# Folding affine maps and biases into per-batch weights, building the butterflies in factors, and one straight line for both phases

**Trace summary.** How to read it: one execution, slowest core, us unless ns; L and a number is a source line. 1 busy time by engine, 2 the same in 40 slices (tenths; PEclk the granted TensorE clock), 3 DMA queues, 4 the chain that set the end, 5 groups by cost and what they waited for, 6 DMA issues and landing times.

```text
span 178.7 us, 2989 instructions
## 1 busy us (share of the span) xinstructions
PE 156.1 (87%) x840; PEld 109.5 (61%) x840; DVE 128.3 (72%) x401; ACT 94.2 (53%) x171; POOL 95.2 (53%) x127
## 2 busy tenths in 40 slices
PE   0679985999999159989997998999999999989992
PEld 0676443476656157657696577595757668665772
DVE  4669791989999997596579659979795968423101
ACT  3044774857643045268627374674856565567340
POOL 2339854312889900374668397759592955523000
PEclk9999999669999956999998799999999999999999
DMA  4876161000000000000000000010101010101011
GB/s 180 290 239 208 61 210 55 0 2 0 2 0 0 0 0 0 4 0 0 0 4 0 0 2 0 4 59 0 59 0 64 2 59 0 59 4 59 15 44 59
DMA packets 6945, 7.77 MB, mean 43 GB/s; under 512 B 2312, under 2 KB 4116, under 8 KB 6932
## 3 DMA queue, kind: packets, MB, share of 16 engines
q1 hardware_dynamic: 6204, 6.96, 11.7%
q10 hardware_dynamic: 728, 0.66, 1.1%
HBM read 5.51 MB, written 2.10 MB: 43 GB/s over the span
## 4 chain that ended last, share of the span: by engine, by line
PE 47%; DVE 14%; issue 11%; SPq 9%; DMA 6%; POOL 5%; ACT 4%; DVEq 1%; ACTq 0%; POOLq 0%
PE bank L1240 14%; PE bank L1225 13%; DMA act<-_L_ffn_down_weights_dram 6%; SPq L361 6%; PE bank L1206 4%; PE bank L1093 3%; DVE prod L332 3%; PE bank L1080 3%; ACT nh L660 2%; POOL rs L497 2%; PE bank L1216 2%; PE bank L1194 2%; DVE fsel L837 2%; POOL nh L476 1%; SPq L351 1%
## 5 line engine op out<-in xcount | busy, mean ns | idle before, releaser
L1240 PE MATMUL bank<-w_down_g,act 128*128 128x128 f32 x256 | 33.4, 278 | 0.7 <-ACT act L678 0.7
L1240 PEld LDWEIGHTS bank<-w_down_g,act 128*128 128x128 f32 x256 | 30.7, 192 | 4.1 <-issue 4.1
L678 ACT ACTIVATE act<-bank,b_up 128x512 f32<-128x512 f32 x32 | 21.9, 684 | 20.8 <-PE bank L1225 20.7
L1225 PE MATMUL bank<-prod,w_up 128*128 128x512 f32 x64 | 30.6, 602 | 0.0
L1080 PE MATMUL bank<-wT,hT 128*128 128x256 f32 x64 | 24.4, 465 | 0.0
L588 ACT ACTIVATE ev<-bank 128x512 f32<-128x512 f32 x16 | 9.4, 596 | 20.3 <-DVE q L851 11.5
L430 POOL TENSOR_TENSOR r<-n,scale_rep 128x512 f32<-128x512 f32 (+1 forms) x8 | 10.1, 1270 | 16.4 <-DVE n L802 13.2
L476 POOL TENSOR_TENSOR nh<-nh,gg_rep 128x512 f32<-128x512 f32 x8 | 10.2, 1271 | 14.0 <-ACT nh L660 14.0
L457 POOL TENSOR_TENSOR qk<-q,ks_rep 128x512 f32<-128x512 f32 x8 | 10.5, 1308 | 13.2 <-ACT ks_rep L634 10.9
L1225 PEld LDWEIGHTS bank<-prod,w_up 128*128 128x128 f32 x64 | 11.3, 197 | 7.9 <-issue 7.9
L1093 PE MATMUL bank<-r,kf 128*128 (+1 forms) x64 | 11.1, 330 | 5.6 <-DVE gs L856 5.6
(11 more groups left out here) (170 smaller groups left out, 304.6 us busy)
## 6 DMA issues: line engine op xcount, KB each, us to landing
x<-L_attn_input_tensor_dram SPq DMA_DIRECT2D x8, 256.0 KB, 5.0
out_dram<-x SPq DMA_DIRECT2D x8, 256.0 KB, 2.0
act<-in_L_ffn_up_weights_dram SPq DMA_DIRECT2D x1, 512.0 KB
act<-_L_ffn_down_weights_dram SPq DMA_DIRECT2D x1, 512.0 KB
wmod_s<-in_L_wmod_dram ACTq DMA_DIRECT2D x1, 384.0 KB, 4.2
act<-in_L_ffn_up_weights_dram SPq DMA_DIRECT2D x1, 256.0 KB
wexp_s<-in_L_ffn_W_exp_dram SPq DMA_DIRECT2D x1, 256.0 KB, 9.2
act<-_L_ffn_down_weights_dram SPq DMA_DIRECT2D x1, 256.0 KB
```

Of the source, the lines that this page charges most:

```text
L678: sc_e.activation(act[:, k, c, :], bank[3 + c % 3][:, :], ACT.Gelu, bias=b_up[:, c:c + 1]).then_inc(gelu_done, 1)
L1225: pe.matmul(bank[3 + c % 3][:, :], w_up[:, c * P:(c + 1) * P], h3T[:, k, :], start=True, stop=True).then_inc(up_mm, 1)
L1240: ins = pe.matmul(bank[6 + k][:, t * P:(t + 1) * P], act[:, k, c, t * P:(t + 1) * P], w_down_g[:, bass.ds(b, 1), c, :].squeeze(1), start=F ...
```

**Old kernel.**

| quantity | before |
|---|---|
| median of 3 runs | 180.41 us (179.53 to 180.68) |
| profiled execution | 180.41 us, its span 178.7 us |
| TensorE matmul (PE) busy | 156.1 us, 87% |
| VectorE (DVE) busy | 128.3 us, 72% |
| GpSimd (POOL) busy | 95.2 us, 53% |
| ScalarE (ACT) busy | 94.2 us, 53% |
| chain that ended last, by engine | PE 47%, DVE 14%, issue 11%, DMA 6%, POOL 5%, ACT 4% |

**Reference program.**

```python
    mod = (_silu(L0_c) @ L0_wmod).reshape(L0_c.shape[0], 6, 1, -1)
    sa, ca, ga, sb, cb, gb = (mod[:, 0], mod[:, 1], mod[:, 2], mod[:, 3], mod[:, 4], mod[:, 5])
    ga = (2 * (ga >= 0) - 1) * jnp.maximum(jnp.abs(ga), 0.25)
    gb = (2 * (gb >= 0) - 1) * jnp.maximum(jnp.abs(gb), 0.25)
    h = _layernorm(x, axis=-1) * (1 + ca) + sa
    x = x + ga * attn(h)
    h = _layernorm(x, axis=-1) * (1 + cb) + sb
    x = x + gb * ffn(h)
```

```python
        q, k, v = phi(x @ Wq.T + bq), phi(x @ Wk.T + bk), x @ Wv.T + bv
        kv = jnp.einsum('nshd,nshm->nhmd', k, v)
        z = 1.0 / jnp.einsum('nlhd,nhd->nlh', q, k.sum(axis=1) + EPS_ATTN)
        ctx = jnp.einsum('nlhd,nhmd,nlh->nlhm', q, kv, z).reshape(b, s, h)
        hs = ctx @ Wd.T + bd + x
        out = layernorm(hs) * gamma + beta

        h = butterfly(x @ W_exp + b_exp, up_weights)
        h = jax.nn.gelu(h + up_bias, approximate=False)
        y = butterfly(h, down_weights) @ W_con + b_con + down_bias
```

**Change tried.** The whole kernel is rewritten. The modulation and the biases of q and k go into a matrix `wp` per batch (`input_weights`), so that the transposed rows need a plain copy; the three-row bias product and the column of ones in the sums are gone, and the shift of the attention output is a term of `m_product`. Of each butterfly only the seven upper stages are multiplied together (`product`, as four 128x128 blocks instead of a 512x512 matrix); the two lowest are mixed into the weights, by VectorE for up and by GpSimd for down. The modulation rows are replicated over the partitions by a DMA through a scratch in DRAM. Normalization scales are taken per group and per normalization (`scale1`, `scale2`, `scale3`), where before one power served the two groups of a batch, or the second normalization of a group and the third of the group before it. r, x normalized and scaled, is made after the sums. All loops are unrolled, and the attention part of groups 0 to 2 stands among the first phase of the later groups. ScalarE does most of the normalizing.

The TensorE functions of the first phase, and the order of the last part:

```diff
-            def qk_product(b, k):
-                g = 2 * b + k
-                pe.wait_ge(hT_ready, g + 1)
-                for t in range(TILES):
-                    if t % 2 == 0:
-
-                        used(pe, phi_ready, 2 * (g - 2) + t // 2 + 1)
-                    o = bank[2 + 2 * k + t // 2][:, t % 2 * 256:t % 2 * 256 + 256]
-                    pe.matmul(o, ones_bf[0:3, :], bias3[:, :], start=True, stop=False)
-                    ins = pe.matmul(o, hT[:, k, t * P:(t + 1) * P], wT[:, 0:2, :], start=False, stop=True)
-                    if t % 2:
-                        ins.then_inc(qk_ready, 1)
-                g = 2 * b + k
-                pe.wait_ge(phi_ready, 2 * g + 2)
-                pe.wait_ge(r_ready, g + 1)
-                if k == 0:
-
-                    pe.wait_ge(g_saved, b + 1)
-                for t in range(TILES):
-                    ins = pe.matmul(bank[6][:, 0:D + 1], kf[:, k, t, :], r[:, bass.ds(TILES * g + t, 1), :].squeeze(1),
-                                    start=(k == 0 and t == 0), stop=(k == 1 and t == TILES - 1))
-                ins.then_inc(sums_done, 1)
-
...
+            def qk_product(g, h):
+                i, b = 2 * g + h, g // 2
+                if h == 0:
+                    pe.wait_ge(tr_out, TR[f"n{g}"] + 1)
+                    pe.wait_ge(wp_ready, b + 1)
+                used(pe, phi_done, i - 2)
+                for t in range(2):
+                    at = (2 * h + t) * P
+                    ins = pe.matmul(bank[2 + i % 3][:, t * 2 * D:(t + 1) * 2 * D], hT[:, g % 2, at:at + P],
+                                    wp[:, b, 0:2 * D], start=True, stop=True)
+                ins.then_inc(qk_mm, 1)
+
+            def sums(g):
+                b, k = g // 2, g % 2
+                pe.wait_ge(phi_done, 2 * g + 2)
+                if g == 0:
+                    pe.wait_ge(mrow_ready, 1)
+                if k == 0:
+                    used(pe, gT_ready, b)
+                for t in range(TILES):
+                    s = 4 * g + t
+                    ins = pe.matmul(bank[6][:, b * D:(b + 1) * D], n1[:, s, :], qk[:, s, D:2 * D],
+                                    start=(k == 0 and t == 0), stop=(k == 1 and t == TILES - 1))
+                ins.then_inc(sum_mm, 1)
+
+            def input_weights(b):
+                pe.wait_ge(a_ready, b + 1)
+                pe.wait_ge(wT_ready, 1)
+                used(pe, wp_ready, b)
+                pe.matmul(bank[5][:, 0:3 * D], a_mat[:, b, :], wT[:, 0:3, :], start=True, stop=True).then_inc(wp_mm, 1)
+
+            def kv_products(b):
+                pe.wait_ge(gT_ready, b + 1)
+                used(pe, kvT_ready, b)
+                used(pe, ks_ready, b)
+                used(pe, m_ready, b)
+                pe.matmul(bank[7][:, D:2 * D], ones_d[:, :], gT[:, b, :], start=True, stop=True)
+                pe.matmul(bank[7][:, 0:D], wp[:, b, 2 * D:3 * D], gT[:, b, :], start=True, stop=True).then_inc(kv_mm, 1)
+
+            def m_product(b):
+                pe.wait_ge(kvT_ready, b + 1)
+                pe.wait_ge(ks_ready, b + 1)
+                pe.wait_ge(d_ready, b + 1)
+                pe.wait_ge(wT_ready, 2)
+                used(pe, m_ready, b)
+                pe.matmul(bank[7][:, 2 * D:3 * D], ks_rep[:, b, :], d_mat[:, b, :], start=True, stop=False)
+                pe.matmul(bank[7][:, 2 * D:3 * D], kvT[:, b, :], wT[:, 3, :], start=False, stop=True).then_inc(m_mm, 1)
+
+            def q_transposes(g):
+                pe.wait_ge(qn_done, g + 1)
+                to = bank_for(f"q{g}")
+                for t in range(TILES):
+                    ins = pe.transpose(to[:, t * P:(t + 1) * P], qn[:, g % 2, t, :], ident[:, :])
...
+            for i in range(GROUPS):
+                up(i, 0)
+                up(i, 1)
+                if i > 0:
+                    down(i - 1, 2)
+                    down(i - 1, 3)
+                up(i, 2)
+                if i + 3 < GROUPS:
+                    q_transposes(i + 3)
+                if i + 1 < GROUPS:
+                    transposes3(i + 1)
+                down(i, 0)
+                up(i, 3)
+                if i + 3 < GROUPS:
+                    attention(i + 3)
+                down(i, 1)
+            down(GROUPS - 1, 2)
+            down(GROUPS - 1, 3)
```

The statistics, the selection and the products of the down butterfly, and the order of GpSimd's list:

```diff
-        def products(eng, i, stages):
-
-            def part(t):
...
-                else:
-                    if t == 2:
-                        eng.wait_ge(fsel_step, 2 * i + 2)
-                    eng.wait_ge(prod_step[i], t)
-                    eng.tensor_tensor(part(t).rearrange("p (c o l) -> p c o l", c=CH, o=2),
-                                      bc(part(t - 1).rearrange("p (c l) -> p c l", c=CH).unsqueeze(2), [P, CH, 2, 2 ** t]),
-                                      bc(fsel[:, i, 2 ** (t + 1):2 ** (t + 2)].rearrange("p (o l) -> p o l", o=2)
-                                         .unsqueeze(1), [P, CH, 2, 2 ** t]),
-                                      ALU.mult).then_inc(t_ready[i] if t == NS - 1 else prod_step[i], 1)
+        def product(eng, i, t, to):
+            if t == 2:
+                return eng.tensor_copy(prod[:, i, 256:264].rearrange("p (o l) -> p o l", o=2),
+                                       chosen(i, 2).rearrange("p (l o) -> p o l", o=2))
+            n = 2 ** t
+            at = 0 if t % 2 else 256
+            before = prod[:, i, 256 - at:256 - at + n]
+            if t < NS - 1:
+                return eng.tensor_tensor(prod[:, i, at:at + 2 * n].rearrange("p (o l) -> p o l", o=2),
+                                         before.unsqueeze(1).to_broadcast([P, 2, n]),
+                                         chosen(i, t).rearrange("p (l o) -> p o l", o=2), ALU.mult)
+            return eng.tensor_tensor(to[:, :, :].rearrange("p j (o m) -> p o m j", o=2),
+                                     before.rearrange("p (m j) -> p m j", j=CH).unsqueeze(1)
+                                     .to_broadcast([P, 2, n // CH, CH]),
+                                     chosen(i, t).rearrange("p (m j o) -> p o m j", j=CH, o=2), ALU.mult)
...
-            def scales(b, k, attn, prev):
-                g = 2 * b + k
-
-                lo, hi = (0 if attn else 4), (8 if prev else 4)
-                if attn:
-                    pool.wait_ge(ln2_stats, g + 1)
-                if prev:
-                    pool.wait_ge(ln3_stats, g)
-
-                    used(pool, n3a_ready, g - 1)
-                    used(pool, n3v_ready, g - 1)
-                used(pool, nh_ready, g - 1)
-                pool.tensor_tensor(ve[:, lo:hi], mv[:, k, lo:hi, 1], eps23[:, lo:hi], ALU.add).then_inc(ln_pool, 1)
-                pool.tensor_scalar(nm[:, lo:hi], mv[:, k, lo:hi, 0], -1.0, None, ALU.mult).then_inc(ln_pool, 1)
-                pool.wait_ge(ln_pool, 3 * g + 2)
-                pool.tensor_tensor(rs[:, k, lo:hi], ve[:, lo:hi], power[:, lo:hi], ALU.pow).then_inc(ln_pool, 1)
-                pool.wait_ge(ln_pool, 3 * g + 3)
-                pool.tensor_tensor(nb[:, k, lo:hi], nm[:, lo:hi], rs[:, k, lo:hi], ALU.mult).then_inc(ln_scale, 1)
...
+            def scale_r(g):
+                pool.wait_ge(sum_mm, g + 1)
+                if g == 0:
+                    pool.wait_ge(rep_in, 16 * B)
+                pool.tensor_tensor(tiles(n1, g), tiles(n1, g), per_tile(g // 2, 0), ALU.mult).then_inc(r_done, 1)
+
+            def add_beta(g):
+                pool.wait_ge(n1a_done, g + 1)
+                pool.wait_ge(n1v_done, min(g + 1, 2))
+                if g == 0:
+                    pool.wait_ge(rep_in, 16 * B)
+                pool.tensor_tensor(tiles(x, g), tiles(x, g), per_tile(g // 2, 2), ALU.add).then_inc(xb_done, 1)
+
+            def divisor(g):
+                b = g // 2
+                pool.wait_ge(ks_ready, b + 1)
+                used(pool, den_done, g - 1)
+                pool.tensor_tensor(qz[:, g % 2, :, :], qk[:, 4 * g:4 * g + 4, 0:D],
+                                   ks_rep[:, b:b + 1, :].to_broadcast([P, TILES, D]), ALU.mult).then_inc(qz_done, 1)
+
+            def gated(g):
+                pool.wait_ge(nh_done, g + 1)
+                pool.tensor_tensor(nh[:, g % 2, :, :], nh[:, g % 2, :, :], per_tile(g // 2, 1),
+                                   ALU.mult).then_inc(gg_done, 1)
+
+            def scale1(g):
+                s = slice(4 * g, 4 * g + 4)
+                pool.wait_ge(mv1_done, g + 1)
+                pool.tensor_scalar(ve[:, 0, :], mv1[:, s, 1], LN_EPS, None, ALU.add).then_inc(ve1_done, 1)
+                pool.wait_ge(ve1_done, g + 1)
+                pool.tensor_tensor(rs1[:, s], ve[:, 0, :], power[:, :], ALU.pow).then_inc(rs1_done, 1)
+                pool.wait_ge(rs1_done, g + 1)
+                pool.tensor_tensor(mr1[:, s], mv1[:, s, 0], rs1[:, s], ALU.mult).then_inc(mr1_done, 1)
+                pool.wait_ge(mr1_done, g + 1)
+                pool.tensor_scalar(nb1[:, s], mr1[:, s], -1.0, 1.0, ALU.mult, ALU.add).then_inc(ln1_scale, 1)
+
```

(212 more changed lines are left out.)

1571 lines of the change are left out of this document (634 added, 937 removed).

**Predicted.** The prediction took GpSimd, with its one fixed order, to set the end: 95 us to the first down-projection, 76 to the last addition and 3 for the store, 174 us in all, between 158 and 189.

**Outcome.** New time over old: 1.1305, so slower.

The changed kernel takes 207.6 us (median, 202.9 to 208.9), the kernel before 180.6 us in the same sessions (179.5 to 182.2). The ratio is 1.1305, with a 95% interval of 1.1229 to 1.1382: slower by 13%. The changed kernel's runs spread by 3%: the ratio rests on the three undisturbed ones (202.9 to 205.7 us), and the profiled execution lies 4.3 us above the fastest, so that a smaller difference between its trace and another is not read.

The account below looks back on a forecast made before the run.

Parts of the forecast that it names:

- TensorE limits the second half before: Kernel before, first down-projection (103.19 us) to VectorE's last addition (175.36 us): the chain of waits runs along TensorE, 10.0 us a group.
- TensorE loses 25 to 30 us of work: Bias products (9.2 us ahead of q/k), single-purpose matrix work, larger butterfly products, row replications and the extra column leave TensorE.
- GpSimd sets the end, with some 71 us of work ahead of the first gated down-weights: GpSimd's fixed order sets the end: some 71 us of work before its first gated down-weight, then 9.5 us a group.
- 8 us at the start and 16 us of waits: Before the first down-projection: GpSimd's time beside its work, with waits for VectorE, ScalarE and TensorE; start near 95 us.
- The loop at 76 us: First down-projection to last addition: six groups of about 9.5 us on GpSimd, waits and the last two's drain, about 76 us.
- The strongest way to the other side: GpSimd's queue waits for statistics VectorE delivers late: first down-projection near 109 us, end about 188; slower by over 1%: 0.28.
- The rival, TensorE's lower clock: First phase, from an experiment's forecast: if the lowered clock is a main part of the loss, keeping TensorE busy gives 190 to 197 us.

Follow-up runs that it names:

- GpSimd relieved: Changed kernel with its 24 powers made products, GpSimd's building of the down butterfly left out and its mixing a copy: 188.7 us, ratio 1.0448.

**Why the prediction was wrong.**

174 us were predicted, faster than the kernel before; 207.6 us were measured, against 180.6. The sum was 95 us to the first down-projection, 76 from there to VectorE's last addition (the loop) and 3 for the store. 24.6 us of the miss lie in the first term (119.6 us), 6.8 in the second (82.8), and about 2 in the third: from the last addition's start to the measured time it is 4.8 us, as it was 5.1 in the kernel before.

**The main cause.** The change laid work on GpSimd until its in-order list, and what waits on it, set most of the pace: it was busy 122.4 us instead of 95.2, and has 48% of the chain that ended last instead of 5%. Two comparisons show it. Turning the reciprocal roots from a power into a multiplication takes 21.2 us from GpSimd and makes the changed kernel 14.4 us faster (207.6 to 193.2); in the kernel before the same edit takes 17.0 us from it and gives a ratio of 0.9876, about 2 us. And with 38.1 us less on GpSimd (122.4 to 84.3: also no building of the down butterfly, its mixing a copy) the ratio to the kernel before falls from 1.1305 to 1.0448, two thirds of the loss; a third is left, though more work was taken off than the change had laid on (27.2 us). The powers only show that GpSimd's time counts; they are not what was added (25.0 us after, 21.7 before). That was the selection and mixing of the down butterfly (7.1 and 6.7 us), arithmetic on the modulation rows (9.1 us) and 7.8 us more of small operations around the powers.

**TensorE limits the second half before: right.** It was busy 29.35 of 30.04 us in three periods.

**TensorE loses 25 to 30 us of work: over-sized, and of less use than meant.** It lost 18.2 us (156.1 to 137.9), part of what remains at a lower clock; with GpSimd relieved it lost 26.0. The 18.2 lie in the first phase. Behind the first down-projection TensorE's work is nearly the same, 71.7 us against 70.8, so little there could become faster than before's 72.2 us. The bias product's removal did pay: with a product of zeros put back in its place the ratio rose from 1.1305 to 1.1993, some 12 us (medians 207.6 and 217.5). It was spent on waits.

**GpSimd sets the end, with some 71 us of work ahead of the first gated down-weights: near, and the figure in part by luck.** GpSimd does set the pace of the loop, but not alone that of the first phase. 71.7 us of work are in the trace; the operations that the estimate listed come to some 45 us (12 x 1.04 + 20 x 1.3 + 3 x 2.3), or 53 with the small ones around each power, and the rest had no row. The 9.1 us on the modulation rows, for one, were not named. For a group in the loop 9.5 us were estimated, and a period of 11.35 us has 8.6 us of work, or 9.4 with the small gaps between its instructions, outside a wait of 1.95 us.

**8 us at the start and 16 us of waits: the step that failed.** Beside its work GpSimd spent 47.8 us instead of 24, and the first down-projection began at 119.6 us, not 95. 31.2 us of these are waits for VectorE's statistics (16.8 + 7.8 + 6.6), 7.5 for the first load of a bias. The prediction laid the work of one engine end to end, and gave a round figure for its hand-offs. But a group passes GpSimd, ScalarE, TensorE and VectorE several times, and each of them serves it only where its own list has come to it: GpSimd was busy 36.8 of the 44 us from 20 to 64 us and made the others wait, then VectorE 23.7 of the 26 us to 90 us, and made GpSimd wait 11.7 us at once.

**The loop at 76 us: too short by 7.** 82.8 us were measured. GpSimd gates a group, waits 1.95 us for VectorE's statistics of it, and only then goes on with three scales and two products for the others; TensorE, with 9.5 us of work a group, is 84% busy. With GpSimd relieved the loop fell to 70.7 us, below the 72.2 of before, and its end was TensorE's alone, so GpSimd is the cause of the excess there. Turning its order round alone changed nothing that can be measured (ratio 1.1401, 1.1304 to 1.1498), as its wait for VectorE gave way to one for ScalarE.

**The strongest way to the other side** was late statistics behind VectorE's butterfly steps, with a first down-projection at 109 us and an end at 188. It came about, as one of several waits: within GpSimd's wait of 11.7 us VectorE spent 3.9 us on these steps (from 69.8 us on) before it came to the statistics. With them left out the first down-projection came at 112.6 instead of 119.6 us, but the ratio, 1.1207 (1.1136 to 1.1279), is not clearly below the changed kernel's 1.1305 (1.1229 to 1.1382). The chance of slower, 0.28, was too low, since a wait was read as an exception where it was the rule.

**What stays open.** In the first phase no part carries the 16.4 us alone. With GpSimd's building of the down butterfly, VectorE's butterfly steps, the powers, or the order of the scores changed, each alone, the first down-projection came at 115.1, 112.6, 112.8 and 112.7 us; with 38.1 us off GpSimd it still came at 113.3, against 103.2 before. The gains don't add up, as the wait moves to the next link: with the scores of all groups first they ended 33 us earlier, and GpSimd then waited 15.7 us for VectorE; with GpSimd relieved its waits for VectorE's statistics grew from 31.2 to 50.1 us (29.9 + 11.7 + 8.5), while VectorE waited 28.0 us for ScalarE's exponentials. What of the last third, some 8 us (the ratio of 1.0448), belongs to which hand-off was not settled; GpSimd and VectorE were not relieved together. The rival, TensorE's lower clock, is not shown to cost anything as far as it could be raised: with products put into its waits the granted clock rose from 0.71 to 0.83 ahead of the first down-projection (from 0.85 to 0.97 early on), which came at 115.7 us instead of 119.6, no more than executions of the changed kernel differ by (202.9 to 208.9 us), and the ratio was 1.1376 (1.1193 to 1.1559). What the rest of the clock would give back no run here shows.

**What to carry to other kernels.**

Before work is moved off the busiest engine, add up by stage what the engine that receives it will have to do, at that engine's own price, and look for a ring: an engine that hands out a value and needs the answer before it goes on pays the answer's whole way each time. Work and waits are two sums. The trace of before gives the price of a single operation (a power over four elements took 1.04 us in both kernels), but each operation of the new list has to be named, and the waits have to be walked through list by list, for each hand-off, and not given as a lump. To test whether an engine sets the end, take the same work off it in both kernels and compare what each gains; what it stops gaining shows where the next link is.

**What the runs showed of the hardware.**

A product of GpSimd and an addition of VectorE, each with two inputs of 512 f32 elements a partition, hinder each other. In the loop GpSimd's product ran from 125.84 us for 1.27 us; VectorE's addition, 0.685 us in the shortest of its eight executions (with GpSimd idle) and 1.74 to 1.75 us in five of them, began at 125.92 and took 1.75 us, about the rest of the product and then the addition (125.84 + 1.27 + 0.69 = 127.80, against an end at 127.67). The Trainium skill, SBUF — State Buffer, section SBUF: two separate sides, says that such a pair shares ports which one of them holds for a whole instruction; the trace agrees with it to 0.13 us.

A power costs far more than its elements suggest: 1.04 us for four elements a partition (1.67 us or more for eight in the kernel before), where the small products beside it take 0.2. And TensorE came out of the longest waits of the first phase slower: after 8.3 us of idleness, and again after 7.7 (at 66.13 us), four transposes took 1.11 us, and the clock granted in them was 0.50 of full speed, the lower of its two levels (1.2 and 2.4 GHz). After 2.9 us of idleness they took 0.66 us, at a granted clock of 1.00, so not every wait ended at the lower level. Its timeline in the kernel after:

```profile
39.05 1.11 PE L969 MATMUL bank<-ident,n 128*128 128x128 f32 x4 [8.31 <-ACT n L597]
...
48.11 0.66 PE L969 MATMUL bank<-ident,n 128*128 128x128 f32 x4 [2.87 <-ACT n L597]
```
